# Weighted attention of a two-layer decoder: exponentials with queries on partitions, turned on TensorE, the weighting shared between VectorE and GpSimd

### What does this kernel compute?

```python
# B 8 (one per core), S 512, D 256, 16 heads of 16, float32
def _L1_xattn_ref(query, key_in, value, group_prob, mask, wq_k, wq_b, wk_k, wk_b, wv_k, wv_b, wo_k, wo_b):
    ...
    q = _split_heads(query @ wq_k + wq_b, H)
    k = _split_heads(key_in @ wk_k + wk_b, H)
    v = _split_heads(value @ wv_k + wv_b, H)
    logits = jnp.einsum('bhqd,bhkd->bhqk', q, k) / jnp.sqrt(jnp.asarray(dh, q.dtype))
    neg = (1.0 - mask.astype(q.dtype)) * -1000000000.0
    logits = logits + neg[:, None, :, :]
    attn = jax.nn.softmax(logits, axis=-1)
    attn = attn * group_prob[:, None, :, :]
    out = jnp.einsum('bhqk,bhkd->bhqd', attn, v)
    out = out.transpose(0, 2, 1, 3).reshape(query.shape[0], -1, H * dh)
    return out @ wo_k + wo_b
...
    x = x + _L0_attn_ref(_layernorm(x, axis=-1), ...)
    x = x + _L0_xattn_ref(ctx_1024, _layernorm(x, axis=-1), ...)
    x = x + _L0_ffn_ref(_layernorm(x, axis=-1), ...)
    x = x + _L1_attn_ref(_layernorm(x, axis=-1), ...)
    x = x + _L1_xattn_ref(_layernorm(x, axis=-1), ctx_1024, ctx_1024, fside_BxSxS2_0, mask_BxSxS2_ik1, ...)
    x = x + _L1_ffn_ref(_layernorm(x, axis=-1), L1_ffn_w1, L1_ffn_w2)
```

### What was edited?

The weighted attention has one pass. ScalarE's exponential, with its row sum, is kept with queries on partitions in one of four places in SBUF (`flat`, two of them in the context's old room), for all four groups. For every second head GpSimd multiplies it there by the matrix. TensorE turns the exponentials, four 128x128 tiles a head, into an e bank; for GpSimd's heads ScalarE copies the bank out, for the others VectorE multiplies it by the transposed matrix on its way out. The products with v work on 128 queries at a time. The matrix is turned once at the start for GpSimd (`turn_g`, `take_g`). The second product of scores, its mask, the ones product, the split, turn and transfer of the maxima go for these units. `HURRY` and `PATIENCE`, and so the order of every unit, have new values.

```diff
-SUMMED_BY_PRODUCT = (0,)
+FLATS = 4
+def by_pool(i):
+    return i % 2 == 0
+def turn_order(n):
+    return [("turn_p", n, g, i + k) for g in range(G) for i in range(0, TH * HG, 2) for k in (1, 0)]
...
-    PATIENCE = {"act": 0, "dve": 0, "pool": 0, "pe": 0, "sp": 400}
+    PATIENCE = {"act": 100, "dve": 50, "pool": 0, "pe": 0, "sp": 700}
@@ pool_program @@
...
+            elif kind == "weigh":
+                g, i = op[2:]
...
+                nc.gpsimd.tensor_tensor(self.flat_of(n, g, i), self.flat_of(n, g, i), self.g[:, TH * half_of(n) + i // HG, :], ALU.mult).then_inc(done, 1)
@@ act_program @@
...
-            elif kind == "total":
+            elif kind == "raise":
...
-                nc.scalar.activation(bank[:], bank[:], ACT.Exp, bias=least, scale=-1.0,
+                nc.scalar.activation(self.flat_of(n, g, i), self.bank_of("search", n, g, i)[:], ACT.Exp, bias=least, scale=-1.0,
                                      accum_out=self.total[:, half_of(n), g, qt, h:h + 1]).then_inc(done, 1)
+            elif kind == "take_p":
...
+                nc.scalar.activation(self.turned_of(n, g, i), self.e_of("turn_p", n, g, i).rearrange("p a c -> p (a c)"), ACT.Copy).then_inc(done, 1)
@@ dve_program @@
...
-            elif kind == "weigh":
...
-                nc.vector.tensor_tensor(e, e, self.gT[:, kt:kt + 1, self.columns(n)].broadcast_to([P, HG, HALF]), ALU.mult).then_inc(done, 1)
+            elif kind == "take_p":
...
+                nc.vector.tensor_tensor(self.turned_of(n, g, i).rearrange("p (t c) -> p t c", t=T), self.e_of("turn_p", n, g, i).rearrange("p a (b c) -> p (a b) c", c=P),
+                                        self.gT[:, :, rows:rows + P], ALU.mult).then_inc(done, 1)
@@ pe_program @@
...
-            if is_weighted(n):
-                    ins = mm(e[:], self.diag_mask, self.maskT[:, kt:kt + 1, self.columns(n)].broadcast_to([P, 2, HALF]), start=False, stop=True,
-                             skip_group_check=True)
-            elif kind == "sums":
...
+            elif kind == "turn_p":
...
+                for kt in range(T):
+                    ins = nc.tensor.transpose(e[:, kt // 2, kt % 2 * P:kt % 2 * P + P], self.flat_of(n, g, i)[:, kt * P:kt * P + P], self.ident[:])
+            elif kind == "values" and is_weighted(n):
...
+                for kt in (c % 2 * 2, c % 2 * 2 + 1):
+                    for hh in range(HG):
+                        ins = mm(self.acc_of(n, g)[32 * hh:32 * hh + 32, qt * P:qt * P + P], self.v[:, attention_of(n) % 2, kt, HG * g + hh, :],
+                                 self.turned_of(n, g, HG * qt + hh)[:, kt * P:kt * P + P], start=kt == 0, stop=kt == T - 1, skip_group_check=True, tile_position=(0, 32 * hh))
```

More of the change, by code:

```diff
@@ L81, in is_weighted, with in_pair @@
     return attention_of(n) == WEIGHTED
-def totals_by_act(n, g):
-    return is_weighted(n) and g not in SUMMED_BY_PRODUCT
+def by_pool(i):
+    return i % 2 == 0
+def in_pair(i):
+    return i // 2 * 2 + 1
+def turn_order(n):
+    return [("turn_p", n, g, i + k) for g in range(G) for i in range(0, TH * HG, 2) for k in (1, 0)]
 def key_tiles(n):
@@ L182 @@
              **dict.fromkeys(("search", "max", "total", "neg", "turn_neg", "take_neg", "max_rows"), "search"),
-             **dict.fromkeys(("scores", "exp", "sums", "weigh", "values", "save"), "weights"),
+             **dict.fromkeys(("scores", "exp", "raise", "weigh", "turn_p", "take_p", "values", "save"), "weights"),
              **dict.fromkeys(("gather", "norm_o", "turn_o", "take_o", "out", "add", "residual"), "merge"),
-             **dict.fromkeys(("project_v", "take_v"), "v")}
+             **dict.fromkeys(("project_v", "take_v"), "v"), **dict.fromkeys(("turn_g", "take_g"), "g")}
@@ L186 @@
     GROUPED = ("search", "weights", "merge")
[L187 to L194, removed]
@@ L237, in describe @@
         op(("load_g",), "sp", 700, [("out", 2)], work=4500)
+        for t in range(T):
+            op(("turn_g", t), "pe", 480, [("load_g",), ("load_ident",)], drain=("take_g", t))
+            op(("take_g", t), "act", act(S), [("turn_g", t)])
         op(("load_w1",), "sp", 1400, [("down", 2 * GATED + 1)], work=9500)
@@ L244, in describe @@
             self.gated(2 * GATED + half, act, dve, pool)
-        op(("vinit",), "pool", 1000, [("values", *last_cell(n)) for n in both_halves(CROSS)])
-        op(("mask",), "dve", 700, [("load_mask", 0), ("norm", 3)])
-        op(("mask_neg",), "dve", 700, [("load_mask", 1), ("norm", 3)])
+        op(("mask_neg",), "dve", 700, [("load_mask",), ("norm", 3)])
         op(("load_gated", 0), "pool", 1200, [("stack", 2, "q", 2)], work=4500)
@@ L313, in attention @@
                 width = keys * len(heads)
-                op(("search", n, g, i), "pe", {1: width / 2.25 + 50 * is_causal(n), 2: 512, 4: 650}[len(heads)], stacked, drain=("total" if totals_by_act(n, g) else "max", n, g, i))
+                op(("search", n, g, i), "pe", {1: width / 2.25 + 50 * is_causal(n), 2: 512, 4: 650}[len(heads)], stacked, drain=("raise" if is_weighted(n) else "max", n, g, i),
+                   after=None if not is_weighted(n) or g + i == 0 else ("search", n, g, i - 1) if i else ("search", n, g - 1, TH * HG - 1))
                 op(("max", n, g, i), "dve", dve(width) + 50 * (a == WEIGHTED), [("search", n, g, i)] + ([("mask_neg",)] if a == WEIGHTED else [])
[L316 to L319, removed]
+                   + ([("turn_neg", *old)] if old else []))
+            if is_weighted(n):
+                self.weighted_group(n, g, act, dve, pool)
+                continue
             op(("neg", n, g), "dve", 280, [("max", n, g, i) for i in range(len(chunks))])
@@ L329, in attention @@
                 for i in range(2):
-                    op(("scores", n, g, kt, i), "pe", 229 * width / HALF + extra, [("max_rows", n, g)] + ([("mask",)] if is_weighted(n) else []),
+                    op(("scores", n, g, kt, i), "pe", 229 * width / HALF + extra, [("max_rows", n, g)],
                        drain=("exp", n, g, kt, i), room="e", after=("scores", n, g, kt, 0) if i else prev and ("scores", *prev, 1))
@@ L334, in attention @@
                 ready = [("exp", n, g, kt, i) for i in range(2)]
-                summed = is_weighted(n) and not totals_by_act(n, g)
-                if summed:
-                    op(("sums", n, g, kt), "pe", 450, ready, late=250, drain=("save", n, g) if kt == 0 else None, room="acc", after=prev and ("values", *prev))
-                if is_weighted(n):
-                    op(("weigh", n, g, kt), "dve", dve(4 * width), ready + [("load_g",)] + ([("sums", n, g, kt)] if summed else []))
-                    ready = [("weigh", n, g, kt)] + ([("vinit",)] if summed else [])
-                op(("values", n, g, kt), "pe", 4 * width / 2.4 + 25, ready + [("take_v", m) for m in key_units(n)], late=250,
[L342 to L346, removed]
+                op(("values", n, g, kt), "pe", 4 * width / 2.4 + 25, ready + [("take_v", m) for m in key_units(n)], late=250,
+                   drain=("save", n, g) if kt == 0 else None, room="acc", after=prev and ("values", *prev))
+            self.group_end(n, g, act)
         prev = before(ATT_UNITS, n, 2)
@@ L351, in attention, with weighted_group @@
         op(("add", n), "dve", dve(512), [("out", n), ("residual", n)])
+    def weighted_group(self, n, g, act, dve, pool):
+        op = self.op
+        turns = turn_order(n)
+        for i in range(TH * HG):
+            op(("raise", n, g, i), "act", 662, [("max", n, g, i)] + [("project_v", m) for m in both_halves(WEIGHTED)], drain=("turn_p", n, g, i), room="flat",
+               after=None if g + i == 0 else ("raise", n, g, i - 1) if i else ("raise", n, g - 1, TH * HG - 1))
+            if by_pool(i):
+                op(("weigh", n, g, i), "pool", 80 + pool(S), [("raise", n, g, i), ("take_g", TH * half_of(n) + i // HG)])
+            no = turns.index(("turn_p", n, g, i))
+            op(("turn_p", n, g, i), "pe", 480, [("weigh" if by_pool(i) else "raise", n, g, i)], drain=("take_p", n, g, i), room="e",
+               after=turns[no - 1] if no else None)
+            if by_pool(i):
+                op(("take_p", n, g, i), "act", act(S), [("turn_p", n, g, i)], after=("take_p", n, g, in_pair(i)))
+            elif i % 2 == 0:
+                op(("take_p", n, g, i), "dve", dve(S) + 50, [("turn_p", n, g, i), ("load_g",)], after=("take_p", n, g, in_pair(i)))
+            else:
+                op(("take_p", n, g, i), "dve", dve(S) + 50, [("turn_p", n, g, i), ("load_g",)], drain=("values", n, g, i // HG * 2 + 1), room="probs",
+                   after=None if g == 0 and i == 1 else ("take_p", n, g, i - 2) if i > 1 else ("take_p", n, g - 1, TH * HG - 1))
+        for c in range(T):
+            op(("values", n, g, c), "pe", 476, [("take_p", n, g, i) for i in range(TH * HG) if i // HG == c // 2] + [("take_v", m) for m in key_units(n)], late=250,
```

(61 more changed lines are left out.)

105 lines of the change are left out of this document (57 added, 48 removed).

### What does the profiler show before the change?

The page is one execution under the profiler, slowest core; times in us unless marked ns, Lnnn a source line. Parts: engine busy times, 40 slices in busy tenths (PEclk is TensorE's granted clock), DMA queues, the critical chain, the costliest instruction groups (busy, mean ns, idle before and its releaser), DMA issues.

```text
span 403.0 us, 6962 instructions; the slowest of 8 cores (396.3 to 403.0 us)
## 1 busy us (share of the span) xinstructions
PE 340.0 (84%) x2618; PEld 204.1 (51%) x2618; DVE 288.5 (72%) x638; ACT 223.3 (55%) x494; POOL 51.2 (13%) x62
## 2 busy tenths in 40 slices
PE   1672899998998999899997989879998799898664
PEld 1461566764543445587884645535454333455323
DVE  3267748677884994424335989796889799997795
ACT  1123138675467678632701753559798679874362
POOL 1344202211120000123212200200020000000100
PEclk9986599999999999999996989998999899999579
DMA  6868905525696000245786530030005000000001
GB/s 176 149 91 166 190 4 86 77 49 71 127 206 105 4 1 8 103 146 102 108 90 210 83 77 4 1 81 2 3 2 80 2 1 3 0 3 2 0 0 55
DMA packets 33382, 26.88 MB, mean 67 GB/s; under 512 B 3882, under 2 KB 31786, under 8 KB 33322
## 3 DMA queue, kind: packets, MB, share of 16 engines
q1 hardware_dynamic: 30964, 23.81, 30.0%
q0 software_dynamic: 2384, 2.62, 4.0%
HBM read 14.95 MB, written 0.52 MB: 38 GB/s over the span
## 4 chain that ended last, share of the span: by engine, by line
PE 52%; DVE 21%; ACT 10%; DMA 7%; issue 5%; SPq 3%; POOL 1%; ACTq 0%; DVEq 0%; POOLq 0%
PE acc L1312 9%; PE e L1280 8%; PE bank L1256 7%; PE bank L1224 6%; PE bank L1345 4%; DVE top L1027 4%; PE bank L1331 3%; DVE bank L1024 3%; SPq L675 3%; DMA bias_row<-in_b_attn 3%; ACT probs L869 3%; DVE probs L1049 3%; ACT bank L877 3%; PE bank L1240 3%; PE bank L1354 3%
## 5 line engine op out<-in xcount | busy, mean ns | idle before, releaser
L869 ACT ACTIVATE probs<-e 128x512 f32<-128x512 f32 x224 | 112.0, 576 | 26.4 <-PE e L1280 13.0
L1027 DVE TENSOR_REDUCE top<-bank 128x1 f32<-128x512 f32 (+2 forms) x152 | 92.4, 655 | 17.1 <-PE bank L1260 13.0
L1256 PE MATMUL bank<-ks,qs 98*128 98x512 bf16 (+3 forms) x256 | 79.1, 361 | 18.5 <-DMA ks<-parts_k 7.5
L1280 PE MATMUL e<-qs,ks 101*128 101x256 bf16 x448 | 78.7, 271 | 4.9 <-ACT probs L869 2.2
L1312 PE MATMUL acc<-probs,v 128*32 128x256 f32 (+1 forms) x896 | 57.0, 378 | 1.6 <-DVE probs L1049 0.9
L1280 PEld LDWEIGHTS e<-qs,ks 101*128 101x128 bf16 x448 | 36.6, 99 | 39.8 <-ACT probs L869 21.5
L1256 PEld LDWEIGHTS bank<-ks,qs 98*128 98x128 bf16 x256 | 24.1, 103 | 49.6 <-issue 13.1
L1024 DVE CUSTOM_DVE_ANT_0 bank<-bank,mneg 128x512 f32<-128x512 f32 x64 | 42.8, 714 | 8.1 <-PE bank L1256 8.0
L1049 DVE TENSOR_TENSOR probs<-probs,late 128x1024 f32<-128x1024 f32 x32 | 38.5, 1242 | 1.0 <-ACT probs L869 0.9
L877 ACT ACTIVATE bank<-bank,top 128x512 f32<-128x512 f32 x48 | 32.0, 672 | 9.9 <-DVE top L1024 9.9
L1312 PEld LDWEIGHTS acc<-probs,v 128*32 128x32 f32 x896 | 24.2, 111 | 25.6 <-issue 9.1
(11 more groups left out here) (117 smaller groups left out, 456.6 us busy)
## 6 DMA issues: line engine op xcount, KB each, us to landing
qs<-parts_q SPq DMA_DIRECT2D x48, 128.0 KB, 4.4
ks<-parts_k SPq DMA_DIRECT2D x48, 128.0 KB, 4.3
weights<-in_w_attn SPq DMA_DIRECT2D x8, 512.0 KB, 5.6
ffn_area<-in_w SPq DMA_DIRECT2D x2, 1024.0 KB, 7.8
bias_row<-in_b_attn SPq DMA_DIRECT2D x4, 256.0 KB, 8.4
late<-in_gT SPq DMA_DIRECT2D x1, 1024.0 KB, 5.6
ffn_area<-in_w_down POOLq DMA_DIRECT2D x1, 768.0 KB, 6.3
x<-in_x SPq DMA_DIRECT2D x2, 256.0 KB, 6.1
```

The lines of the kernel that those rows point to most:

```text
L869: nc.scalar.activation(self.probs_of(n, g, kt)[:, 2 * i:2 * i + 2, q0:], self.e_of("scores", n, g, kt, i)[:, :, q0:], ACT.Exp, scale=ISCAL ...
L1027: ins = nc.vector.tensor_reduce(out, bank[:, 0:keys * len(heads)].rearrange("p (h c) -> p h c", c=keys), AX.X, ALU.max)
L1256: ins = mm(bank[:, k * keys:(k + 1) * keys], self.qs[0:K_SEARCH, half_of(n), h, qt * P:(qt + 1) * P], self.ks[0:K_SEARCH, attention_of(n) ...
L1280: ins = mm(e[:, hh, q0:], self.ks[0:K_ALL, attention_of(n) % 2, h, kt * P:(kt + 1) * P], self.qs[0:K_ALL, half_of(n), h, q0:], start=hh == ...
```

### How long did it take before?

| | us |
|---|---|
| median of 3 runs | 405.72 (402.39 to 406.42) |
| profiled execution | 404.77, span of its slowest core 403.0 |
| busy PE / DVE / ACT / POOL | 340.0 / 288.5 / 223.3 / 51.2 |
| spans of the 8 cores | 396.3 to 403.0 |

### What happened to the run time?

The edit saved 4.7% of the run time.

The changed kernel takes 385.95 us (385.42 to 392.44, 4 runs) against 404.84 us (402.39 to 406.42, 4 runs): a ratio of 0.9534, 95% interval 0.9468 to 0.9601. Its profiled execution took 386.28 us, with spans of 378.7 to 384.5 us on the eight cores.

A forecast was written before the change was run, and what follows sets the result against it. VectorE, with ScalarE close behind, was taken to bound the weighted attention. VectorE's demand falls by some 20 us, ScalarE's by 9; 16 of the 20 count as gained, so 405.7 - 16 is about 390 us, between 380 and 402.

The forecast's parts named there:

- its 16 us: Whole kernel: of some 20 us less VectorE demand in the weighted attention, 16 us counted as gained, 405.7 to about 390 us.
- VectorE bounds the weighted attention, and taking 20 us from it is the gain: Weighted attention: VectorE, busy 18.79 of 20 us, bounds with ScalarE close behind; its demand falls by some 20 us.
- VectorE loses 17.6 us of products: Weighted attention: 32 weighings of 1242 ns (39.7 us) give way to 32 half-size products from PSUM (22.1 us).
- ScalarE loses 9 us: Weighted attention: 64 exponentials (38.5 us) and small copies (3 us) go; summed exponentials, 32 copies and factors come.
- GpSimd's products take 37 us: Weighted attention: GpSimd gets 32 products of about 1158 ns, which fit beside a stretch of 80 us or more.
- Two engines that stand level fill neither as well: Weighted attention: VectorE and ScalarE, nearly level, alternate in a chain through three banks and fill less well than before; unsized.
- The shorter tail is worth a few us: End of weighted attention: the maxima's round trip through SyncE and the late exponentials go, shortening the tail a few us.
- TensorE trades about evenly: Weighted attention: 64 pairs of score products with mask become 64 turns of four 128x128 tiles, about even; sums are shed.
- The new order is worth 3 us either way: Other units: their order is drawn anew, worth perhaps 3 us faster or slower.
- The way to the other side: GpSimd's products stall VectorE over SBUF, all 37 us at worst: loss of 17, about 422 us; slower by over 1%: 0.08.

### Why the kernel became faster, and where the prediction was right or wrong

The main cause is a pair. The second pass over the scores went, and half of VectorE's products went to GpSimd. In the whole kernel, as a share of the time before, one pass alone gave nothing, half of the products alone 1.85%, both together 4.7%:

| | VectorE weighs all | VectorE weighs half |
|---|---|---|
| two passes | 1.00 (0.998 with a new order) | 0.982 (half left out, new order) |
| one pass | 1.001 (new order) | 0.953 (the change, half on GpSimd) |

In the weighted attention itself, from the first row maximum to the last normalisation, in the mean of the eight cores, each alone gave something and both together more than the sum:

| us | VectorE weighs all | VectorE weighs half |
|---|---|---|
| two passes | 102.0 (99.7 with a new order) | 94.0 |
| one pass | 94.6 | 79.9 |

Of the 22 us, 7 come only with both, and 9 of 20 if the kernel before in its new order is the measure. With one pass and all products on VectorE the time between the last row maximum and the last normalisation was 7.3 us instead of 22.1, but VectorE, busy 19.91 of 20 us, stretched the row maxima over 87.9 us instead of 79.5; what was left of the gain went ahead of the weighted attention, and the kernel took 403.6 us. With two passes and half of the weighings left out, VectorE had room (busy 82% of the stream of maxima), but the tail stayed at 17.4 us, and the kernel gained 1.85%. The change has both: maxima in 71.2 us, tail in 8.7 us. Given one pass, the 32 products moved to GpSimd, 21.9 us at 684 ns, brought 4.8%, some 19 us, nearly their full length, although ScalarE got 32 copies for them.

The prediction said 390 us, between 380 and 402; 385.95 us was measured. The number came in part by luck: its 16 us were VectorE's relief with some taken off, while the measured 21.7 us of the weighted attention are 8.3 us of its stream and 13.4 us of its tail, and some 3 us are lost again outside. Point by point:

- **VectorE bounds the weighted attention, and taking 20 us from it is the gain.** This step failed. It read a busy share of 94% as a bound (and the slices as seven to nine tenths, where one shows six). With half of the weighings left out of the old kernel and its order kept, 16 us less of VectorE's work moved the time by 0.3%, and in an order searched for it 17 us less moved it by 1.7%. The forecast number held because the change also removed what stood right behind VectorE.
- **VectorE loses 17.6 us of products.** Right: 38.5 us became 21.5 us, 17.0 us. The page's sum fell by 22.5 us.
- **ScalarE loses 9 us.** Mis-sized: its busy time fell by 4.0 us. The exponential that writes to SBUF took 711 ns and not the 672 ns of the one written back to PSUM (2.5 us for the 64), and every one with a row sum brings a read of the accumulator of about 0.2 us (some 3.6 us for the 16 more), which the sum had left out. When ScalarE was relieved of some 5 us in the two-pass kernel, the time did not move clear of the noise (0.979 against 0.982).
- **GpSimd's products take 37 us.** A little short: 40.8 us, 1277 ns each. The 1158 ns that it reckoned with belong to a sum with one bf16 operand.
- **Two engines that stand level fill neither as well.** Wrong: up to the last row maximum VectorE was busy 91% of the time and ScalarE 92%, against 89% and 83% before, and at 320 to 340 us VectorE worked 19.41, ScalarE 19.44 and TensorE's rows 19.90 of 20 us.
- **The shorter tail is worth a few us.** The largest error: the tail fell from 22.1 to 8.7 us, 13.4 us. With one pass and VectorE at full work the tail shrank as much, but half of that was lost again in a longer stream of maxima.
- **TensorE trades about evenly.** Its busy time fell from 340.0 to 328.0 us, but busy rows of TensorE say little of its limit; what the second pass cost TensorE itself was not measured apart.
- **The new order is worth 3 us either way.** The old kernel in a new order gave 0.998, inside that. It mattered more where the work had changed: the one-pass kernel with all products on VectorE went from 1.011 to 1.001.
- **The way to the other side, GpSimd slowing VectorE.** It did not happen here: VectorE's maxima took 712 ns and its products 684 ns with GpSimd at work as without. It is real elsewhere: the two-pass kernel with the weighing shared in SBUF took 414.0 us, 2.4% more, as VectorE's product went from 711 to 1287 ns. The difference in the code is that VectorE's maxima and products after the change have one operand in PSUM, where that product had both in SBUF.

What stays open: which part of the second pass holds it, TensorE's extra products with the mask, the in-order places behind exponentials, or the trip of the maxima. Taking the trip away by itself was not tried on the chip. Open too is how much of the gain is TensorE's clock. Over the stream of maxima it was 1.00 on all eight cores after the change and 0.95 to 0.98 before. In the old kernel in its new order the cores that had 0.96 at 270 to 350 us took 98.7 to 98.9 us for the weighted attention and those with 0.91 to 0.94 took 100.8 to 101.4. From that I estimate that the clock may hold 2 or 3 of the 22 us; no run tests it.

### What carries over to other kernels?

An engine that is 94% busy need not be the bound: look also at what is left to do when its main stream ends. Here 22 us lay behind the last row maximum, and relief of VectorE alone left 17 of them. When two costs hide each other, test each alone and both, for the single experiments do not add up to the gain; and compare the changed stage beside the whole, since a gain there can be lost ahead of it. And work moved from VectorE to GpSimd ran beside it here where VectorE's own large operations had an operand in PSUM, and not where both of their operands lay in SBUF.

### What did the runs show of the hardware?

- A 128x512 float32 product of two SBUF operands took VectorE 711 ns alone and 1287 ns in the mean beside the same product on GpSimd, which took 1593 ns; with VectorE reading PSUM and SBUF, 684 ns and 1277 ns.
- Those 1277 ns are no slowdown: GpSimd's float32 sum of the same size (x with `bias_row`) took 1.27 us at 81.28 us of the kernel before, and in the two-pass kernel with the weighing shared its product in SBUF took 1.27 us at 323.87 us, where VectorE had none beside it. Its sum with a bf16 second operand (`parts_k`) took 1158 ns.
- The granted clock, here the mean of a stretch over its two levels of 1.2 and 2.4 GHz, stood at 1.00 from 240 to 340 us in the changed kernel. In the kernel before it was 0.91 at 260 to 280 and at 300 to 320 us, where TensorE's rows were busy 17.35 and 16.44 of 20 us. Behind the weighted attention it was lower than before: 0.69 from 352 us on against 0.76 from 372 us on, in a part that took 32.5 us against 31.0. These two stretches of the changed kernel and of the kernel before:

```profile
352.00:384.50 32.50, 19.38 (x99) 10.62 (x100) 22.90 (x61) 12.21 (x16) 1.85 (x4) 0.69 0.05 17
```

```profile
372.00:403.00 31.00, 18.00 (x100) 9.71 (x100) 23.09 (x62) 12.24 (x16) 1.85 (x4) 0.76 0.05 18
```
